# A four-layer graph network: edge tables kept in slot order, and two 26-row products on row groups of their own

## The diff under test

Every table of node rows (`x1`, `x3`, `x4`) gets a second part behind the nodes, with one row for each edge slot. Stages store their rows there in slot order with plain transfers and don't scatter them by destination; gathers by source read through a map, made once by carrying the slot numbers as two more columns of the hidden table. Gathers by destination go: slots are loaded plainly, and a scan with the `keep` row fills the value of one slot of the run into the others (backwards from the last slot, or forwards from the first). The first message round therefore runs from the last group to the first, with its scans reversed. The destination's logits are made in the second layer and filled backwards in the score stage. The weights of the 26 edge features lie twice, on partitions 0 to 25 and 32 to 57, as do the features, and the two halves' products stand one behind the other.

```diff
+def fetch_kept(pool, rows, table, column, n, here):
+    for u in range(QUAD):
+        pool.indirect_dma_start(out=rows[:, u, :], out_offset=None, in_=table,
+                                in_offset=bass.IndirectOffsetOnAxis(ap=column(QUAD * n + u), axis=0)).then_inc(here, 16)
...
 # hidden_nodes, vector (rows are P + 2 wide now)
+                dve.tensor_scalar(h[n % 4][:, :, P:], g.node_cols[:, :, :], float(n * GROUP), None, ALU.add)
+                dve.tensor_copy(h[n % 4][:, :, 0:P], in_tiles(ps_t[n % 4])).then_inc(h_done, 1)
 # sage_first, scalar (the scatter into h1 stays)
-                    act.copy(flat3(rows[k % 2]), ps_d[:, :]).then_inc(rows_done, 1)
+                    act.copy(rows[k % 2][:, :, P:], g.slot_cols[:, k * QUAD:(k + 1) * QUAD, :])
+                    act.copy(rows[k % 2][:, :, 0:P], in_tiles(ps_d)).then_inc(rows_done, 1)
 # sage_second
-                    spread(pool, g.x1, rows[m % 2], g.of_goal, m, g.nodes, scattered[m % 2])
+                    sp.dma_start(slot_rows(g.x1, k, g.kept), rows[k % 2][:, :, :]).then_inc(rows_stored[k % 2], 16)
+                    sp.dma_start(g.x1_dstT[:, slots(k)], rowsT[k % 2][:, :]).then_inc(rowsT_stored[k % 2], 16)
+                    sp.dma_start(g.dst_logits[:, slots(k)], dst_logit[k % 2][:, :]).then_inc(logit_stored[k % 2], 16)
+                    turn_tiles(pe, ps_x, rows[k % 2], g.ident).then_inc(rows_turned, 1)
+                    pe.matmul(ps_x[:, :], g.att_dst[:, :], rowsT[k % 2][:, :], start=True, stop=True).then_inc(l_summed, 1)
+                    act.copy(rowsT[k % 2][:, :], ps_x[:, :]).then_inc(rowsT_done, 1)
+                    dve.scalar_tensor_tensor(dst_logit[k % 2][:, :], goes_on[k % 2][:, :], 1.0, ps_x[0:2 * HEADS, :], ALU.subtract, ALU.mult
+                                             ).then_inc(logit_done, 1)
+                    dve.tensor_copy(g.map_src[:, k * QUAD:(k + 1) * QUAD, :], at_src[k % 3][:, :, P:]).then_inc(mapped, 1)
 # scores
-                fetch(pool, at_dst[k % 3], g.x1, g.of_dst, k, dst_rows[k % 3])
-                    turn_tiles(pe, ps_d, at_dst[k % 3], g.ident).then_inc(dst_turned, 1)
-                    pe.matmul(ps_l[:, :], g.att_dst[:, :], dstT[k % 3][:, :], start=False, stop=True).then_inc(l_summed, 1)
-                    act.copy(logit[k % 3][:, :], ps_l[:, :]).then_inc(logit_done, 1)
-                    dve.tensor_copy(dstT[k % 3][:, :], ps_d[:, :]).then_inc(dstT_done, 1)
+                    dve.tensor_tensor_scan(spread_ends[k % 3][:, ::-1], goes_on[k % 3][:, ::-1], ends[k % 3][:, ::-1], first,
+                                           ALU.mult, ALU.add).then_inc(ends_spread, 1)
+                    dve.tensor_tensor(logit[k % 3][:, :], ps_l[0:2 * HEADS, :], spread_ends[k % 3][:, :], ALU.subtract).then_inc(logit_done, 1)
 # attend
-                    spread(pool, g.x3, rows[k % 2], g.of_goal, k, g.nodes, scattered[k % 2])
+                    sp.dma_start(slot_rows(g.x3, k, g.kept), rows[k % 2][:, :, :]).then_inc(stored[k % 2], 16)
+                    dve.tensor_tensor(ending[k % 2][:, :], dev.scale(h, 1), g.valid_last[:, k * QUAD:(k + 1) * QUAD], ALU.mult).then_inc(ending_done, 1)
 # edge_round
-                    fetch(pool, at_dst[j % 3], hv, g.of_dst, j, dst_rows[j % 3])
+                    sp.dma_start(at_dst[n % 3][:, :, :], slot_rows(hv, q, g.kept)).then_inc(dst_rows[n % 3], 16)
-                    dve.tensor_copy(dstT[n % 4][:, :], ps_t[0][:, :]).then_inc(dstT_done, 1)
+                    dve.tensor_tensor_scan(along(dstT[n % 4]), along(keep[n % 3]), along(ps_t[0]), first, ALU.mult, ALU.add).then_inc(dstT_done, 1)
+                    if not last_round:
+                        dve.tensor_tensor_scan(along(count[n % 3]), along(keep[n % 3]), g.one[:, 0:1].broadcast_to([P, GROUP]), first,
+                                               ALU.mult, ALU.add).then_inc(counted, 1)
-                        pe.matmul(ps_hid[m][:, :], w1e[:, t, c], edge[k % 2][:, :], start=False, stop=True).then_inc(hid_summed, 1)
+                    for m in range(2):
+                        r = slice(m * ROWS, (m + 1) * ROWS)
+                        pe.matmul(ps_hid[m][:, :], w1e[r, t, :], edge[k % 2][r, :], start=False, stop=True).then_inc(hid_summed, 1)
 # the first round's result is stored in slot order; only the last round scatters
-                    act.copy(flat3(res[n % 2]), ps_t[0][:, :]).then_inc(res_done, 1)
+                    for j in range(QUAD):
+                        c = place(n) * QUAD + j
+                        last = act.activation(res[n % 2][:, j, :], in_tiles(ps_t[0])[:, j, :], ACT.Copy, scale=g.valid_first[:, c:c + 1])
```

More of the change, by code:

```diff
@@ L16 @@
 CHUNKS = 16
+ROWS = 32
 EPS = 1e-5
@@ L112, in turn_tiles @@
     for j in range(QUAD):
-        last = pe.transpose(psum[:, j * P:(j + 1) * P], tile[:, j, :], ident[:, :])
+        last = pe.transpose(psum[:, j * P:(j + 1) * P], tile[:, j, 0:P], ident[:, :])
     return last
@@ L385, in _ @@
         def _(sp):
+            counts = g.count_row.rearrange("o (t p) -> (o t) p", p=P)
             for n in range(of):
+                if n == 4:
+                    for k in range(2):
+                        sp.dma_start(count[k][:, :], counts[k * half:(k + 1) * half, :]).then_inc(count_here, 16)
                 need(sp, summed, n - 5)
@@ L407, in _ @@
                     turn_columns(pe, ps_t[m % 4], hT[m % 3], g.ident).then_inc(turned, 1)
+                if n == 12:
+                    pe.wait_ge(count_here, 32)
+                    for k in range(2):
+                        last = pe.transpose(ps_c[:, k * half:(k + 1) * half], count[k][:, :], g.ident[0:half, 0:half])
+                    last.then_inc(count_turned, 1)
         @block.scalar
@@ L468, in sage_first @@
         meanT, dstT, eT = ([ph.sb(f"{n}{b}", [P, GROUP]) for b in range(2)] for n in ("meanT", "dstT", "eT"))
-        rows, pre = ([ph.sb(f"{n}{b}", [P, QUAD, P]) for b in range(2)] for n in ("rows", "pre"))
+        rows, pre = ([ph.sb(f"{n}{b}", [P, QUAD, wide]) for b in range(2)] for n, wide in (("rows", P + 2), ("pre", P)))
         ps_a, ps_v, ps_t, ps_u, ps_g = (ph.ps(n) for n in ("ps_a", "ps_v", "ps_t", "ps_u", "ps_g"))
@@ L750, in _ @@
             all_landed(sp, x3_stored, of)
+            for sems in (rows_stored, rowsT_stored, logit_stored):
+                all_landed(sp, sems, edges)
         @block.gpsimd
@@ L881, in _ @@
                 if (k := edge_at(h, 3)) is not None:
-                    reusable(dve, scattered, k, 64)
+                    reusable(dve, rows_stored, k)
+                    need(dve, rows_turned, k - 1)
                     dve.tensor_tensor(rows[k % 2][:, :, :], v[k % 2][:, :, :], per_node(dev.scale(h, 1)), ALU.mult).then_inc(rows_done, 1)
@@ L897, in scores @@
         x4 = [ph.sb(f"x4{b}", [P, QUAD, P]) for b in range(3)]
-        at_src, at_dst = ([ph.sb(f"{n}{b}", [P, QUAD, P]) for b in range(3)] for n in ("at_src", "at_dst"))
-        srcT, dstT = ([ph.sb(f"{n}{b}", [P, GROUP]) for b in range(3)] for n in ("srcT", "dstT"))
-        logit = [ph.sb(f"logit{b}", [2 * HEADS, GROUP]) for b in range(3)]
+        at_src = [ph.sb(f"at_src{b}", [P, QUAD, P]) for b in range(3)]
+        srcT = [ph.sb(f"srcT{b}", [P, GROUP]) for b in range(3)]
+        logit, goes_on, ends, spread_ends = ([ph.sb(f"{n}{b}", [2 * HEADS, GROUP]) for b in range(3)] for n in (
+            "logit", "goes_on", "ends", "spread_ends"))
         ps_v, ps_r, ps_h, ps_z, ps_o = (ph.ps(n) for n in ("ps_v", "ps_r", "ps_h", "ps_z", "ps_o"))
-        ps_s, ps_d, ps_l = ph.ps("ps_s"), ph.ps("ps_d"), ph.ps("ps_l", [2 * HEADS, 512])
+        ps_s, ps_l = ph.ps("ps_s"), ph.ps("ps_l")
         x_here, x4_stored = ph.sems("x_here", 4), ph.sems("x4_stored", 3)
@@ L907, in scores @@
              "part_done", "newT_done", "new_turned", "x4_done"))
[L908 to L912, removed]
+        src_rows, goes_here, ends_here = (ph.sems(n, 3) for n in ("src_rows", "goes_here", "ends_here"))
+        srcT_stored, logit_stored = ph.sems("srcT_stored", 3), ph.sems("logit_stored", 3)
+        src_turned, srcT_done, l_summed, ends_spread, logit_done = (ph.sem(n) for n in (
+            "src_turned", "srcT_done", "l_summed", "ends_spread", "logit_done"))
         block = ph.block()
@@ L922, in edge_at, with back @@
             return k if not odd and 0 <= k < edges else None
+        def back(k):
+            return edges - 1 - k
         @block.sync
@@ L944, in _ @@
             all_landed(sp, x4_stored, of)
-            for sems in (rows_stored, srcT_stored, dstT_stored, logit_stored):
+            for sems in (srcT_stored, logit_stored):
                 all_landed(sp, sems, edges)
@@ L1202, in attend @@
             "srcT_here", "dstT_here", "keep_here", "alpha_here", "own_here"))
-        eT_here, rows_here, scattered = ph.sems("eT_here"), ph.sems("rows_here"), ph.sems("scattered")
+        eT_here, rows_here, stored = ph.sems("eT_here"), ph.sems("rows_here"), ph.sems("stored")
```

(63 more changed lines are left out.)

179 lines of the change are left out of this document (111 added, 68 removed).

## What the kernel has to compute

```
x = LN(x + sage(x))       # mean over incoming edges of x[src], relu, and again: two rounds
x = LN(x + gat(x))        # 8 heads, softmax over incoming edges and the node itself, projection, LN
x = LN(x + mlp(x, segment_sum(edge_attr_128, dst)))
for t in range(2):        # message rounds, MH = 256, he = edge_attr_26
    m  = relu(concat[hv[dst], hv[src], he] @ w1[t] + b1[t]) @ w2[t] + b2[t]
    a  = segment_sum(m, dst)
    gx, gh = a @ wih[t].T + bih[t], hv @ whh[t].T + bhh[t]
    r, z = sigmoid(gx_r + gh_r), sigmoid(gx_z + gh_z)
    hv = (1 - z) * tanh(gx_n + r * gh_n) + z * hv
x = LN(x + hv)
```

## The kernel as it stood

| | |
|---|---|
| median of 3 runs | 5085.51 us |
| the profiled execution's own time | 5093.48 us |
| its span | 5091.7 us |
| TensorE busy | 4275.0 us (84%) |
| VectorE busy | 3651.8 us (72%) |
| ScalarE busy | 2412.4 us (47%) |
| GpSimd busy | 3238.7 us (64%) |
| mean granted clock of TensorE | 0.944 |

### Its profile

One profiled execution on the slowest core, in us unless ns is written; L12 is line 12 of the kernel. 1 busy time (PEld: TensorE's weight loads), 2 busy tenths in 40 slices (PEclk: granted clock), 3 DMA queues, 4 the chain that ended last, 5 costly groups with the idle time before them and its releaser, 6 DMA issues. The chain is left out here.

```text
span 5091.7 us, 65080 instructions
## 1 busy us (share of the span) xinstructions
PE 4275.0 (84%) x17634; PEld 2489.3 (49%) x17634; DVE 3651.8 (72%) x5878; ACT 2412.4 (47%) x6900; POOL 3238.7 (64%) x3125
## 2 busy tenths in 40 slices
PE   7699999968777799942888688869999978999997
PEld 4477777745555344421555355534444434444443
DVE  4488888878887666746999799966555545666665
ACT  3355555467777556631777666643222222222222
POOL 2577777678888677740444423247777757777775
PEclk9899999989999899976999899989999998999998
DMA  8777777655655477743666345543333323333331
GB/s 285 239 216 226 226 225 223 194 166 170 179 167 176 156 232 235 234 135 106 199 202 199 111 160 174 171 131 106 100 100 100 101 70 95 89 90 94 88 89 55
DMA packets 547157, 803.29 MB, mean 158 GB/s; under 512 B 85597, under 2 KB 241872, under 8 KB 546798
## 3 DMA queue, kind: packets, MB, share of 16 engines
q1 hardware_dynamic: 446743, 602.27, 37.8%
q0 software_dynamic: 96672, 193.59, 12.9%
q10 hardware_dynamic: 3383, 3.27, 0.2%
HBM read 513.56 MB, written 298.95 MB: 160 GB/s over the span
## 5 line engine op out<-in xcount | busy, mean ns | idle before, releaser
L135 POOL DMA_INDIRECT x<-attend_rows,of_goal_s x196 | 219.1, 1118 | 437.6 <-DVE attend_rows L1386 374.8
L127 POOL DMA_INDIRECT round_at_src<-x,of_src_s x392 | 397.7, 1014 | 119.6 <-issue 119.3
L127 POOL DMA_INDIRECT round_at_dst<-x,of_dst_s x392 | 383.8, 979 | 123.9 <-issue 118.5
L1444 POOL TENSOR_TENSOR nodes_rstd<-nodes_shifted,nodes_minus_half 128x4 f32<-128x4 f32 x98 | 135.7, 1385 | 330.3 <-DVE nodes_shifted L1516 330.3
L1690 ACT ACTIVATE round_hid<-round_ps_hid,cols_s 128x512 f32<-128x512 f32 x196 | 134.1, 684 | 312.2 <-PE round_ps_hid L1643 309.9
L1746 DVE TENSOR_TENSOR_SCAN round_total<-round_keep,round_total,round_hid 128x512 f32<-128x512 f32 x192 | 241.8, 1275 | 41.0 <-ACT round_hid L1690 33.6
L135 POOL DMA_INDIRECT out<-round_res,of_goal_s x196 | 236.1, 1205 | 54.5 <-issue 53.3
L127 POOL DMA_INDIRECT first_at_dst<-in_x,of_dst_s x196 | 225.0, 1148 | 59.9 <-issue 59.9
L135 POOL DMA_INDIRECT x<-second_rows,of_goal_s x196 | 220.9, 1127 | 57.9 <-issue 52.1
L135 POOL DMA_INDIRECT x<-round_res,of_goal_s x196 | 198.9, 1015 | 86.3 <-issue 58.9
L127 POOL DMA_INDIRECT second_at_src<-h,of_src_s x196 | 202.1, 1031 | 80.1 <-issue 58.5
(11 more groups left out here) (373 smaller groups left out, 13173.9 us busy)
## 6 DMA issues: line engine op xcount, KB each, us to landing
x<-first_x SPq DMA_DIRECT2D x196, 256.0 KB, 4.0
hidden_xT<-in_xT SPq DMA_DIRECT2D x98, 256.0 KB
h<-hidden_h POOLq DMA_DIRECT2D x98, 256.0 KB, 4.7
first_xT<-in_xT SPq DMA_DIRECT2D x98, 256.0 KB, 3.0
second_x<-x SPq DMA_DIRECT2D x98, 256.0 KB, 3.0
x<-second_x SPq DMA_DIRECT2D x98, 256.0 KB
scores_x_in<-x SPq DMA_DIRECT2D x98, 256.0 KB
x<-scores_x SPq DMA_DIRECT2D x98, 256.0 KB, 3.9
```

The lines of the kernel that those rows point to most:

```text
L127: pool.indirect_dma_start(out=rows[:, u, :], out_offset=None, in_=table, in_offset=bass.IndirectOffsetOnAxis(ap=index[:, QUAD * n + u:QUAD ...
L135: pool.indirect_dma_start(out=table, out_offset=bass.IndirectOffsetOnAxis(ap=goal[:, QUAD * n + u:QUAD * n + u + 1], axis=0), in_=rows[:, ...
L1444: pool.tensor_tensor(rstd[:, n % 3, :], shifted[:, n % 3, :], minus_half[:, :], ALU.pow).then_inc(rstd_done, 1)
```

## A guess before measuring

Each stage was given its own limit: TensorE in round one, GpSimd's transfers in round two, gathers with TensorE in scores, VectorE in attention. The terms summed to -260 us, shortened a little to 4835 us, between 4765 and 4920.

## Measured

New time over old: 0.9579, so faster.

The changed kernel takes 4870.6 us (median of 4 runs, 4869.0 to 4875.2) against 5084.6 us before: a ratio of 0.9579, 95% interval 0.9563 to 0.9596, so 214 us less. The profiled span went from 5091.7 to 4867.8 us. TensorE is busy for 4141.6 us (85%), VectorE for 3786.7 (78%), ScalarE for 2449.2 (50%) and GpSimd for 2133.0 (44%, from 3238.7); TensorE's mean granted clock is 0.944 again. One execution of the kernel without the attention stage's small multiply, further down, took 22798.8 us; nothing on record explains it, and it is left out.

A forecast was written before the change was run, and what follows sets the result against it.

The forecast's parts named there:

- The second layer: Second layer: from 13.3 to about 12.2 us a group, VectorE-bound with a logit product added; -55 us.
- The second round: Second message round: falls from 17.3 us a group to TensorE's pace, some 15.0 us; 49 x 2.3 = -113 us.
- The first round: First message round: TensorE-bound at about 15.9 us a group, to 15.3 with one 26-row product partly hidden; -30 us.
- The score stage: Score stage: from 10.4 to 8.9 us a group, with four transposes and a product off TensorE; -73 us.
- The attention stage: Attention stage, at 99% VectorE: gains a small dependent multiply; +7 us.
- The last node stage: Last node stage: stays as it was; 0 us.
- The way to the other side: First message round: backward scans cost twice 1.27 us, four add 5 us a group, 250 us; kernel at about 5100 us.

## Review

### Why the prediction held in sum, and which step of it was wrong

The kernel was forecast at 4835 us, between 4765 and 4920, and took 4870.6, with 214 us gained where 260 had been summed up. That the sum is near is luck. By the traces the second layer came out 154 us dearer than forecast, and the score stage, both message rounds and the last node stage together 125 us cheaper. With the first error alone the kernel would have ended near 4989 us, with the others alone near 4710, both outside the range.

**What set the outcome.** The gain comes from indirect transfers that GpSimd no longer issues and, in the two message rounds, from 26-row products that run side by side; a badly placed wait in the second layer takes 99 us of it back. GpSimd issues the indirect transfers (gathers and scatters of 128 rows), and before the change it was full in four stages. Its busy time and the gaps put down to issue fill the stretch in the second layer (1200 to 1600 us) and in the first message round (3500 to 4100 us):

```profile
L135 POOL DMA_INDIRECT x<-second_rows,of_goal_s x120 | 135.7, 1131 | 32.5 <-issue 32.5
L127 POOL DMA_INDIRECT second_at_src<-h,of_src_s x119 | 121.1, 1017 | 36.3 <-issue 36.0 <-DVE second_v L878 0.3
...
L757 POOL TENSOR_TENSOR second_extra<-second_x,row 128x512 f32<-128x512 f32 x60 | 75.0, 1276 | 0.7
```

```profile
L127 POOL DMA_INDIRECT round_at_src<-x,of_src_s x152 | 157.3, 1035 | 46.3 <-issue 46.0 <-PE round_ps_t L113 0.3
L135 POOL DMA_INDIRECT x<-round_res,of_goal_s x153 | 155.1, 1014 | 46.6 <-issue 46.6
L127 POOL DMA_INDIRECT round_at_dst<-x,of_dst_s x154 | 149.6, 971 | 46.9 <-issue 46.9
```

and likewise in the score stage (229 us busy and 71 of gaps in 300) and the second round (399 and 103 in 500, to rounding). With transfers gone, three of these stages fell to the pace of the next engine; the second layer is told below. With four idle gathers a group put back in the second round alone the kernel took 5008.5 us instead of 4870.6, and that round 868.6 us, against 736.3 in the changed kernel and 892.3 before. With four put back in the score stage alone the kernel took 5005.0 us, and the stage 546.2, against 419.7 and 530.2. But the next engine stood close behind. In the second round 55 us of the 156 come only with the two 26-row products side by side: with each behind its own half the round takes 791.5 us. In the score stage TensorE was busy for 290 of 300 us before, so its four transposes and its product had to go as well; no run put them back. Against these gains stands the second layer, 669.5 us before and 768.3 after.

**The second layer was forecast 55 us faster and became 99 us slower.** The step that failed: TensorE's and VectorE's new work was added to their busy time, and the stage was taken to end where VectorE is full. Where the new work stands in each engine's order was not looked at. The transposes of the slot rows stand near the front of TensorE's half step, and wait 3.11 us for rows that VectorE finishes at the end of the half step before; VectorE then waits 3.1 us for the products behind them. With these transposes moved to the end of the half step, and all work kept, a pair of half steps fell from 15.2 to 11.8 us and the kernel to 4708.2 us; with the whole chain left out it took 4708.3 us. So the wait costs 162 us by the medians (167 by the ratios to the kernel before), and the work that was summed up next to nothing. The reason given for a gain there was that VectorE would no longer wait for scattered rows (2.3 us a group). That wait did go, and placed well the stage takes 598.6 us, 71 less than before; behind the wait stood GpSimd, which was full.

**The clock made that wait dearer.** TensorE's granted clock was 0.89 on average over 400 us of the stage, and 1.00 with the transposes moved. Right behind the 3.11 us wait it was 0.50, and a product took 1.91 us against 1.02 elsewhere: these are its lower and its upper level (1.2 and 2.4 GHz). The forecast gave the clock no term.

**The second round was forecast at -113 us and gave -156.** The limit was named rightly, and two terms were mis-sized. A group was to fall from 17.3 to 15.0 us; over 48 groups it fell from 17.0 to 14.3, 132 us in all. I had counted only part of one 26-row product as hidden. It is hidden whole: four instructions side by side take 1.16 us to the next start, two alone 1.05, and pulling the two apart cost 55 us in the second round and 28 in the first (4960.5 us in all). The Trainium skill, in "TensorE: Matmul & The Clock Gate", "Why this matters for your kernels", says that small products on different groups of 32 partitions run concurrently; the trace agrees, with 1.16 us for both. The other 23 us are the round's start, put at nothing: its first gate product comes 31.7 us behind the end of the round ahead, where it came 54.7 us behind. Before, GpSimd issued the last scatters first, and its first gather started 15.8 us behind that end, 5.3 now; with the four idle gathers a group back the first gate product comes 41.8 us behind.

**The first round was forecast at -30 us and gave -64.** It was taken to be TensorE's, at 15.9 us a group, with 15.4 us of TensorE's own work. That was misread: GpSimd was full there, by the lines above, and with the two products apart, which is TensorE's work as it was, a group takes 14.9 us. On average a group fell from 15.4 to 14.3 us, 51 us in 48 groups, of which the products side by side give 27. The other 13 us are the start again (28.5 us to the first gate product, where it took 41.6). That the 24 us left are GpSimd's is read from the traces; no run put transfers back in this round. The two new scans did lengthen VectorE's path to the new state, but TensorE waits only 0.7 us a group for it.

**The score stage was forecast at -73 us and gave -110.5.** It was placed at 8.9 us a group; TensorE and VectorE fill it together (100.0 and 98.79 of 100 us) at about 8.2. Before, GpSimd had held it at 10.3.

**The attention stage was forecast at +7 us and gave +22.** Its 7 us are 0.14 us a group, about the added multiply's own length (155 ns). The multiply that needs its result has to wait for it, and VectorE, busy for 397 of 400 us before, now was for 387. Without the added multiply the stage takes 20 us less, 0.41 us a group.

**The last node stage was forecast at 0 and gave -11.** Its first TensorE instruction comes 5.8 us behind the end of the stage ahead, where it came 17.0 us behind, with GpSimd's last scatters in between.

**The way to the other side did not come.** Scans that run backwards were feared at twice the price. The two new ones of the first round took 1273 and 1275 ns each, where the same scan takes 1273 forwards in the second.

### What to carry to other kernels

When work is added to an engine that takes its instructions in order, compare where in the step it stands with where its input is finished: four transposes in the wrong half of a step cost 162 us, and the same ones at its end nothing that the kernel's time showed. Find the engine whose idle time is only gaps between its own issues: here it set four stages. What is taken from it is paid back as far as the next engine's pace, and put back alone it costs in full (132 and 125 us for four gathers a group). Small products gain from row groups only as neighbours; place them side by side and test it by pulling them apart. Look also at the starts of stages: with fewer transfers at the end of one stage and the beginning of the next, work came 11 to 23 us sooner in three places.

### What the runs showed that was not expected

The same four multiply-adds of VectorE in the second layer took 1.14 us in one half step and 3.00 us in the next. The slow ones lie beside GpSimd's two additions: of the stage's 392 multiply-adds, the 42 that ran mostly beside an addition took 2.08 us each on average, and the 350 that met none 0.345. The kernel before, VectorE and then GpSimd:

```profile
1400.65 1.14 DVE L878 SCALAR_TENSOR_TENSOR second_v<-second_out,second_dev_rstd,second_extra 128x128 f32<-128x128 f32 x4
...
1405.53 3.00 DVE L878 SCALAR_TENSOR_TENSOR second_v<-second_out,second_dev_rstd,second_extra 128x128 f32<-128x128 f32 x4
```

```profile
1405.08 2.50 POOL L757 TENSOR_TENSOR second_extra<-second_x,row 128x512 f32<-128x512 f32 x2
```

In the changed kernel the additions lie elsewhere, and from 1200 to 1600 us the mean of one multiply-add is 348 ns, against 521. The Trainium skill, in "SBUF — State Buffer", "SBUF: two separate sides", says that a VectorE operation with two SBUF inputs and a GpSimd operation that reads SBUF share a port pair that one of them holds alone. The trace agrees: 3.00 us beside the additions, 1.14 without. No run here moved the additions alone.

A gather of 128 rows in the score stage took 1436 ns on average (1900 to 2200 us) where VectorE was 99% busy, and 1004 ns where it was 75% busy, with the idle gathers put back. What stretches it wasn't tried.

A 26-row product costs more than a full one of the same width when it stands between full ones: 1.05 us to the next start against 0.86.
